# fp32 block transposes issued singly between fp16 matmuls, in a two-layer graph kernel

### Which function is being tuned?

```python
# layer 0
mask = adj > 0
head = mask / max(sqrt(sum(mask * mask, -1)), 1e-12)
inc  = adj + head                      # 2048 x 2048
x1   = layernorm(x + (inc @ x) / sum(inc, -1))
# layer 1
q, k, v = x1 @ Wq.T + bq, x1 @ Wk.T + bk, x1 @ Wv.T + bv
a    = q @ k.T / sqrt(256) + adj + adj
out  = layernorm(x1 + softmax(a, -1) @ v)
```

### Which lines change?

The four transposes of a group are no longer issued together behind the matmuls. In the second stage, the first of them comes after the second matmul of the chunk, the last after the fifth, and the last matmul of the chunk follows. The waits for the exponentials and for the transposes' bank (`lo_done`) therefore stand ahead of the whole chunk, where they stood between its matmuls and its transposes. In the first stage, one transpose comes after the second of the three matmuls of each block, and the wait for `inc` stands ahead of the first product group. Steps 2 to 4 of the first stage, step 1 and the last step of the second stage keep the old order. Amounts of work, banks and the queues of the other engines are the same.

```diff
+            def turn_block(src, g, i, bank):
+                c = (g * LANES + i) * P
+                turned = nc.tensor.transpose(bank[:, i * P:(i + 1) * P], src[:, c:c + P], ident[:, :])
+                if i == LANES - 1:
+                    turned.then_inc(trans_done, 1)
...
-            def product_group(b, g, right):
-                for j in range(g * LANES, (g + 1) * LANES):
+            def product_group(b, g, right, turn=None):
+                for i in range(LANES):
+                    j = g * LANES + i
                     for a, (left, c) in enumerate(((t_hi[b], 0), (t_hi[b], D), (t_lo[b], 0))):
                         last = nc.tensor.matmul(ps_o[b][:, 0:D], left[:, j, :], right[:, j, c:c + D],
                                                 start=(j == 0 and a == 0), stop=(j == NT - 1 and a == 2))
+                        if a == 1 and turn is not None:
+                            turn_block(turn, g, i, ps_s[g])
...
+                mixed = trans == ((0,), (1,), (2,), (3,)) and prod
                 for g in range(NG):
                     pe.wait_ge(lo_done, t * NG + (g + 1 - NG))
                     if prod:
                         if g == 0:
                             pe.wait_ge(z_done, t - 2)
-                        product_group(1 - b, g, x_split)
+                        if g == 0 and mixed:
+                            pe.wait_ge(inc_done, t + 1)
+                        product_group(1 - b, g, x_split, turn=(inc[b] if mixed else None))
...
-                    if trans:
+                    if trans and not mixed:
                         for i in trans[g]:
                             if i == 0:
                                 pe.wait_ge(inc_done, t + 1)
                             transpose_group(inc[b], i, ps_s[i])
...
-            def qk_chunk(t, b, c, first=False):
+            def qk_chunk(t, b, c, first=False, turn=False):
...
+                if turn:
+                    if c == 0:
+                        pe.wait_ge(exp_done, t)
+                    pe.wait_ge(lo_done, (t + (NT - 1)) * NG + (c - 1))
                 cs = slice(c * BANK, (c + 1) * BANK)
                 for k in range(KD):
                     for a, (left, right) in enumerate(((yt_hi[b], xt_hi), (yt_hi[b], xt_lo), (yt_lo[b], xt_hi))):
                         last = nc.tensor.matmul(ps_s[c][:, :], left[:, k, :], right[:, k, cs],
                                                 start=(k == 0 and a == 0), stop=(k == KD - 1 and a == 2))
+                        if turn and 0 < 3 * k + a < 5:
+                            turn_block(prob, c, 3 * k + a - 1, ps_t[c % 2])
...
                 for c in range(NG):
-                    qk_chunk(t, b, c)
-                    prob_transposes(t - 1, c)
+                    qk_chunk(t, b, c, turn=True)
```

More of the change, by code:

```diff
@@ L430, in layer1_step @@
                             transpose_group(inc[b], i, ps_s[i])
-                    elif g == NG - 2:
+                    elif not trans and g == NG - 2:
                         x1_transpose(t - 2, b)
```

### What does the profiler show before the change?

The page is one execution under the profiler, slowest core; times in us unless marked ns, Lnnn a source line. Parts: engine busy times, 40 slices in busy tenths (PEclk is TensorE's granted clock), DMA queues, the critical chain, the costliest instruction groups (busy, mean ns, idle before and its releaser), DMA issues.

```text
span 361.2 us, 7984 instructions
## 1 busy us (share of the span) xinstructions
PE 341.7 (95%) x2780; PEld 272.8 (76%) x2780; DVE 250.6 (69%) x608; ACT 189.1 (52%) x306; POOL 60.2 (17%) x94
## 2 busy tenths in 40 slices
PE   0969998999999999999999999999999999999994
PEld 0858887998999999975876777677767776776683
DVE  3798898888887789555567557755765576558543
ACT  1647898888888884344442334343334433343350
POOL 1582333222222221120000000000000000000001
PEclk9999999999999999999999999999999999999998
DMA  7943354333333333003321331234123402340000
GB/s 232 383 186 117 125 178 166 118 118 116 116 116 116 116 116 118 0 0 118 117 70 65 131 131 47 84 131 131 32 99 131 131 15 116 131 131 15 13 6 29
DMA packets 10577, 38.89 MB, mean 108 GB/s; under 512 B 1216, under 2 KB 6208, under 8 KB 6720
## 3 DMA queue, kind: packets, MB, share of 16 engines
q1 hardware_dynamic: 10560, 38.67, 30.7%
HBM read 36.57 MB, written 2.10 MB: 107 GB/s over the span
## 4 chain that ended last, share of the span: by engine, by line
issue 56%; PE 32%; DVE 5%; ACT 2%; DMA 2%; POOL 1%; SPq 1%; POOLq 0%; DVEq 0%; ACTq 0%
PE ps_o L373 19%; PE ps_s L366 7%; PE ps_t L400 2%; PE ps_t L407 2%; DVE inc L797 2%; DMA bk_s<-in_bk 2%; DVE inc L707 2%; ACT mask L561 1%; PE ps_t L343 1%; PE ps_t L385 1%; POOL rstd L288 1%; DVE t_lo L717 1%; ACT t_hi L567 1%; DVE mask L786 1%; ACT sign L555 1%
## 5 line engine op out<-in xcount | busy, mean ns | idle before, releaser
L373 PE MATMUL ps_o<-v_split,t_hi 128*128 128x256 f16 x512 | 84.7, 273 | 0.0
L373 PE MATMUL ps_o<-x_split,t_hi 128*128 128x256 f16 x480 | 81.7, 273 | 0.2
L567 ACT CAST t_hi<-ps_t 128x512 f16<-128x512 f32 x60 | 35.1, 586 | 87.7 <-PE ps_t L366 87.7
L373 PE MATMUL ps_o<-v_split,t_lo 128*128 128x256 f16 x256 | 69.8, 273 | 0.0
L373 PE MATMUL ps_o<-x_split,t_lo 128*128 128x256 f16 x240 | 65.4, 273 | 0.0
L717 DVE TENSOR_TENSOR t_lo<-ps_s,t_hi 128x512 f16<-128x512 f32 x68 | 45.9, 685 | 19.6 <-ACT t_hi L567 19.5
L288 POOL TENSOR_TENSOR rstd<-var_eps,minus_half 128x1 f32<-128x1 f32 x32 | 20.7, 647 | 222.4 <-DVE var_eps L732 222.4
L373 PEld LDWEIGHTS ps_o<-v_split,t_hi 128*128 128x128 f16 x512 | 50.1, 98 | 5.6
L373 PEld LDWEIGHTS ps_o<-x_split,t_hi 128*128 128x128 f16 x480 | 46.3, 98 | 6.1 <-DVE t_lo L717 0.8
L483 PE MATMUL ps_s<-xt_hi,yt_hi 128*128 128x512 f16 x128 | 48.5, 379 | 0.0
L483 PE MATMUL ps_s<-xt_lo,yt_hi 128*128 128x512 f16 x128 | 48.5, 379 | 0.0
(11 more groups left out here) (90 smaller groups left out, 455.9 us busy)
## 6 DMA issues: line engine op xcount, KB each, us to landing
adj_s<-in_adj SPq DMA_DIRECT2D x30, 1024.0 KB, 5.1
adj_s<-in_adj SPq DMA_DIRECT2D x4, 512.0 KB, 6.7
xs<-in_x SPq DMA_DIRECT2D x4, 512.0 KB, 8.1
out<-out_t SPq DMA_DIRECT2D x16, 128.0 KB, 4.9
wq_s<-in_wq SPq DMA_DIRECT2D x1, 256.0 KB, 5.5
wk_s<-in_wk SPq DMA_DIRECT2D x1, 256.0 KB, 5.5
wv_s<-in_wv_t SPq DMA_DIRECT2D x1, 256.0 KB, 9.5
bv_s<-in_bv SPq DMA_DIRECT2D x1, 128.0 KB, 9.6
```

Of the source, the lines that this page charges most:

```text
L373: last = nc.tensor.matmul(ps_o[b][:, 0:D], left[:, j, :], right[:, j, c:c + D], start=(j == 0 and a == 0), stop=(j == NT - 1 and a == 2))
L567: nc.scalar.copy(t_hi[b][:, g * LANES:(g + 1) * LANES, :], bank[:, :]).then_inc(hi_done, 1)
```

### What were the times without the change?

| | before |
|---|---|
| median of three runs | 362.68 us |
| span of the profiled execution | 361.2 us |
| TensorE matmuls (PE) busy | 341.7 us, 95% |
| TensorE weight loads (PEld) busy | 272.8 us, 76% |
| VectorE (DVE) busy | 250.6 us, 69% |
| ScalarE (ACT) busy | 189.1 us, 52% |
| transposes of `inc`, 256 | 277 ns each |
| transposes of `prob`, 240 into `ps_t` | 273 ns each |

### Did it help?

Change in run time: +1.0%.

The changed kernel took 367.48 us, the median of four runs (366.19 to 368.18), beside 362.93 us for the kernel before (four runs, 362.58 to 364.11): a ratio of 1.0105, 95% interval 1.0073 to 1.0137. It is slower by about 4.5 us; the interval of the ratio allows 2.6 to 5.0 us.

The account below looks back on a forecast made before the run. TensorE was taken to bound both stages. With no gain from single transposes and no change in the first stage, the second stage's 13 x 0.27 = 3.5 us of delay gave 366.2 us, slower, range 363.4 to 368.8 us.

Parts of the forecast that it names:

- Single transposes save and cost nothing: Both stages: a transpose costs almost only its own streaming, 108 ns, so issuing them singly brings no gain.
- The moved bank wait costs: Second stage: chunk 2 waits for `t_lo` of chunk 0 and starts late, 0.27 us a step, 3.5 us over thirteen steps.
- VectorE's chain didn't come earlier: Second stage: the chain behind the previous product sets `t_lo`'s time, not the transposes, so VectorE can't bring it earlier.
- The exponentials came in time: Second stage: the exponentials, over at 262.64 and moved some 0.5 us later, still precede the next step's start near 263.7.
- The first stage stays as it is: First stage: the moved wait is for `inc`, ready over a microsecond before it is needed, so no change.
- The way to the other side: Singles overlap better, 10 ns each over some 370 transposes, bank free within 0.1 us of need: near 360.5 us; faster, chance 0.12.

### Why was the prediction right, and where it was short?

**The main cause.** In the steady part of both stages TensorE had almost no break before, and the change gave it breaks. In the second stage the wait for the transposes' PSUM bank moved from between a chunk's six score matmuls and its four transposes to ahead of all of them, where two matmuls didn't need it. With this wait and the one for the exponentials moved and nothing else changed, that stage took 179.99 us, against 177.66 before and 180.08 with the whole change. With the whole change but the bank's wait directly before the first transpose, it took 177.65 us. This is 2.4 of the 4.5 us. Another 1.25 us are in the first stage, by the order of two pieces of TensorE's work.

**Single transposes save and cost nothing: right.** The prediction read from the trace that four fp32 transposes in a row took 0.43 us, 108 ns each, with no gap where the type changes. Issued singly they take 0.11 us of TensorE each, and with all of them single, and the bank's wait late, the second stage was as long as before to 0.01 us. The Trainium skill ("TensorE: Matmul & The Clock Gate", Back-to-back issue gap) gives 518 cycles, 216 ns, as the gap of a single matmul of 512 columns in isolation at the full clock; the trace agrees, with 0.22 us from one to the next in every order. The same section's sustained figure of 131 ns for 512 columns was not reached in any run here.

**The moved bank wait costs: right, and somewhat too dear.** A step has four chunks of scores, 0 to 3, and two banks for the transposes, so chunk 2 needs the bank of chunk 0, which is free when VectorE's `t_lo` of chunk 0 (the low fp16 half of the turned block) has ended. The prediction set 0.27 us a step for this over thirteen steps, 3.5 us. In the step it read, chunk 2 came 0.28 us late (due at 258.43, started at 258.71), and 0.06 us of that was the hand-over from `t_lo`, weight load included. VectorE's chain didn't come earlier for it, as predicted: `t_lo` ended 3.33 us after z, the start of the step's residual on VectorE, before and after. The exponentials came in time, as predicted (over at 266.43, the next step's first matmul at 267.42). But the steps' periods grew by 0.27 to 0.29 us and 0.17 to 0.19 us in turn, the last by 0.08, and the first two not at all: 2.4 us. That is the term that was mis-sized. In the step whose z starts at 193.51, `t_lo` of chunk 0 ended 3.09 us later, at 196.60, and chunk 2 started on time at 196.66; in later steps it ended 3.33 and 3.23 us after z in turn, and chunk 2 came 0.28 and 0.16 us late. VectorE's steps 2 and 3 are written out ahead of its loop, and steps 4 and on are in it, which fits the two free steps; no run tested that. The prediction had seen that the next step was kinder by 0.1 us, and still set the harder step's delay for all thirteen.

**The first stage stays as it is: wrong.** It took 1.25 us more. The prediction looked only at the wait for `inc`, ready over a microsecond before it is needed, and was right on that one in the steady steps: `inc` ended at 116.81 where the product was due at 117.86. It didn't hold in the first step that the change mixes: there `inc` ended at 56.48, and the product stood for it until 56.64, 0.66 us after the transposes of x1 ahead of it where it was 0.25 us before. That costs nothing in the end: the kernel that has this wait and single transposes, with the four transposes named below put back, spends the same 0.66 us there, and its first stage is as long as before.

What it missed is that the transposes of group 1 (a step has four groups, each of twelve product matmuls and four transposes) used to stand behind the small products that start ScalarE's and VectorE's chain (`v_y_product`), and now stand ahead of them. The chain starts 0.43 us later against TensorE's own order, and x1, the first layer's output at its end, comes 0.45 us later against that order too. TensorE transposes x1 as the last thing in each step, and so in the loop's body. Before, x1 was ready 0.51 us ahead of that; after, it is ready 0.06 us before the transposes are due, and at the loop's end the next product came 0.82 us behind it, 0.46 us late.

With these four transposes moved together and nothing else changed in the kernel before, the first stage took 137.41 us against 136.55. With them back behind the small products and the rest of them single, it took 136.57. With them ahead but x1's transposes behind the next product group, it took 135.89 us, against 137.85 with x1's transposes in their place, and the kernel 362.08 us. So the loss needs both, the late x1 and the place at the loop's end. The trace of the changed kernel agrees: between the loop's two steps x1 was once ready only 0.21 us ahead of its transposes, and the product followed 0.46 us behind x1 and not 0.82.

What TensorE does in these 0.7 to 0.8 us between x1 and the next product is not a wait for data: the product was due at 117.86 and started at 118.32, and the `t_lo` and `inc` that it waits for had ended at 114.55 and 116.81. The two transposes of x1 take 0.22 us of the time. In the kernel before, x1 was ready early enough for that time to pass behind running matmuls. A reading that no run tests is that TensorE's sequencer, held at the wait for x1, can only then take up the loop's branch, the registers and the next waits; the runs show the time and where it arises, not its parts. The Trainium skill ("Advanced Engine Details and Errata", Control Flow Timing) gives about 51 ns for a branch and 108 ns for one with a comparison; no run here shows them apart. By these figures, an estimate, a branch would be a small part of 0.7 us.

**The total: near, in part by luck.** 366.2 us was predicted and 367.48 measured. The second stage's term was 1.1 us too large and the first stage's 1.25 us too small, and these two errors cancel. The two stages make 3.7 of the 4.5 us between the medians. The other 0.9 us is not shown to be the change's: in the profiled execution it lies in the start, where tile 1's z came 1.20 us later, in instructions that the change leaves alone. That start varied from 41.63 to 44.76 us over the kernels run, and the kernel before alone took from 362.50 to 364.63 us in 24 runs. TensorE's granted clock was at 1.2 GHz for a part of the start in every profiled execution but that of the kernel before, those with the earliest start among them.

**The way to the other side** was that singles would hide better among long matmuls, 10 ns each for some 370 transposes (384 were moved), and end near 360.5 us. No such saving showed: the second stage, with 208 of them, was as long as before to 0.01 us.

### What carries over to other kernels?

When work is mixed into a run of matmuls, put each wait directly ahead of the first instruction that needs it: 0.43 us of distance in eleven steps was worth 2.4 us here. On an engine that is busy throughout, look at every other engine's chain that its order starts, not only at the waits that the change moves, and follow each to where it comes back. A wait that ends late is dearest at the end of a loop's body: give it other work between itself and the loop's end.

### What did the runs show of the hardware?

- fp32 transposes of 128x128 and fp16 matmuls can alternate one by one on TensorE at no cost: 0.11 and 0.22 us each, in groups or mixed, and a stage of 177.65 us against 177.66.
- The profile's releaser can be wrong at a loop's end. It named a `t_lo` for 0.26 us of idle time, while the value waited for had been reached 3.8 us earlier. The idle time went away when the two transposes of x1 were moved behind the next product group, with no `t_lo` made earlier.
- From the end of the VectorE instruction waited for at the end of TensorE's loop to the first matmul of the next round, 0.73 to 0.86 us passed, with two short transposes in between, in the kernel before, in the change and in three variants of it. Between the two steps inside the loop's body it was once 0.46 us.
- From the end of VectorE's `t_lo` to the start of TensorE's matmul that waited for it, 0.06 us passed, weight load included.
